# One shared order of turns replaced by an order for each engine, in a block-quantized transformer layer on eight cores

## The diff under test

Every engine gets a string of its own, in which each letter is one operation or a few. Empty turns are gone, and pieces that held several operations are split into single ones. GpSimd and SyncE, which issue the transfers, have a new letter `P`: a wait for rounded weight blocks (GpSimd) or for added other tiles (SyncE). The bias row of the output projection is loaded at the start to partition 32 of the tile that has the value bias in partition 0. The logarithm of a softmax denominator waits for the denominators' matmuls (`s_den`) and no more for the mixture's that follow them.

```diff
-ORDER = (
-    "JWWIIWIJIbIWWIaIabacdeabfafoWobhIcbhadWWefbfJaaoavbcIbmdoamghaechfqqarfJrdvgeuubbWqrmqorquahfoorqrbf"
...
-def take_turns(chains):
-    for c in ORDER:
-        if c in chains:
-            next(chains[c])
+ORDERS = {
+    "sync": (
+        "JJJJPPmuuuuumuuuuumPPuuuuuPmPPuPuPuuuPPmuPPuPuuuuumPuPPPPuumuPuPPuPPuuuuuummmuuummnmuuumnnmmn"
+    ),
+    "gpsimd": (
+        "ffffgggggWWWWWWWWWWWWWWWWWWffffggPPPPPPfgfgffPfPfPgffgkgkPgPgPqppggggPgPPPgxPggggPPPPPkxPPkkPPpp"
+        "zzpPzPpPpzpzpzpzzPpzppzpzpzPpPpp"
+    ),
+    "tensor": (
+        "oooooggoooqqqqqqqqgoooogooooqqqqqqooqqooggooooqqqgoooqqqqqoooogogkqqqqqqkqqkggkggkkgkxxyxkkyykyx"
...
+    "vector": (
+        "acaacaaaacaaceaaeaeeaaccmmmmmcmmmcmmcmmmuuuuuuuuuuummmmmmmmmmmmmuuuuuuuuauaumuamaacaaeaemaaamamm"
...
+    "scalar": (
+        "bbbdbdffddffhhbhhbvvbbvbbvvrrrrvrrrrvddffvhdhdffvhbhbbbrbrbrddrffrrbhrbrvhddvffhhdvrdbffrrhdbrdd"
...
+def take_turns(engine, chains):
+    for c in ORDERS[engine]:
+        next(chains[c])
...
 # sync
+            def pace():
+                for k in range(NSTEP):
+                    E.wait_ge(s_add, k + 1)
+                    yield
 # gpsimd
+                E.dma_start(out=brow[0:1], in_=bv_in).then_inc(s_brow, 16)
                 yield
+                E.dma_start(out=brow[32:33], in_=bo_in).then_inc(s_brow, 16)
+                yield
...
-                        E.dma_start(out=brow, in_=bo_in)._wait_ge(s_value, NSLOT).then_inc(s_brow, 16)
+                        E.wait_ge(s_value, NSLOT)
                         load_xa(2)
...
+            def pace():
+                for n in range(len(JOBS)):
+                    E.wait_ge(s_round, add_done(n))
+                    yield
 # tensor, mix
                     for par in range(2):
-                        E.matmul(psS[64 * par:64 * par + 64, :], ones64[0:M, :], eTs[k][0:M, par, :],
-                                 start=True, stop=True)
+                        ins = E.matmul(psS[64 * par:64 * par + 64, :], ones64[0:M, :], eTs[k][0:M, par, :],
+                                       start=True, stop=True)
+                    ins.then_inc(s_den, 1)
+                    yield
...
 # vector, mix
+                    E.wait_ge(s_mix, n + 1)
                     E.tensor_tensor(out=oT_at(s, m, 0, 512), in0=psV, in1=rTs[n % 2], op=ALU.mult)._wait_ge(s_rden, 2 * n + 2).then_inc(s_oT, 1)
 # scalar, reciprocals
-                    E.activation(out=rTs[k], in_=psS, func=ACT.Ln)._wait_ge(s_mix, n + 1).then_inc(s_rden, 1)
+                    E.activation(out=rTs[k], in_=psS, func=ACT.Ln)._wait_ge(s_den, n + 1).then_inc(s_rden, 1)
+                    yield
                     E.activation(out=rTs[k], in_=rTs[k], func=ACT.Exp, scale=-1.0)._wait_ge(s_rden, 2 * n + 1).then_inc(s_rden, 1)
```

More of the change, by code:

```diff
@@ L133, in take_turns @@
-def take_turns(chains):
-    for c in ORDER:
-        if c in chains:
-            next(chains[c])
+ORDERS = {
[8 more added lines that the diff above has]
+        "oooooggoooqqqqqqqqgoooogooooqqqqqqooqqooggooooqqqgoooqqqqqoooogogkqqqqqqkqqkggkggkkgkxxyxkkyykyx"
+        "kxkyyykxykyxkygxkkkyyggxggyykykxyygkxyykxkgkkgkyygkxkyygkkkxyykyxkyykxkxkykyykxkyykxykyxkkkyypxy"
+        "ypxyypxyypxpyypyxypxyypxyypxyypxyppxpypppyypxyypxyypyypypppppppppppp"
+    ),
+    "vector": (
+        "acaacaaaacaaceaaeaeeaaccmmmmmcmmmcmmcmmmuuuuuuuuuuummmmmmmmmmmmmuuuuuuuuauaumuamaacaaeaemaaamamm"
+        "eemmmmmmmcuucacuauuauaaccaeeuuuuauamamaaccaeeamammmmkakmaaamceemmcmamauauaauaucaceaeeauauauukuuc"
+        "caeuceaacckmmmmmmuakcaeecmkmukemukmkmkmmkkukuuuuuuummmmmuuummmykykmmkmmmykacacykaeamcmkckakamuce"
+        "mumucakcayuccacaeuaeaceuukckmymukaeamcyuukcyukakaemcakccamucmukeemymukukcacamymkemumkmykukukkuku"
+        "uyukykmmkmmmmkmuukyukykkymmkmmmymkkukuumukuuuuuyuuuyuupmpymummmmpypuymumumpypuuyuuuupypuuyuuzupn"
+        "pmpnmpnunmnmpmpymmmpypuuyzumupypuypypppnnpnpnnuzupupupupuuuupuppp"
+    ),
+    "scalar": (
+        "bbbdbdffddffhhbhhbvvbbvbbvvrrrrvrrrrvddffvhdhdffvhbhbbbrbrbrddrffrrbhrbrvhddvffhhdvrdbffrrhdbrdd"
+        "brdrffrrhhkhdbdbrbrdddrdrbbrdrdvvrrbbvddxxyyvvkkxyyxvyxyybbyxdvdbbyxdbdbybdbdbbdkxddbdbvyyykdyxd"
+        "bbyyxdydvxbbbbdyddydybbvxdydyxyykkxyyvxvxvyyyyxyyvxyyxyykxyyxyvyxyzvxyyyvzxyyxzyyxyyxyyzxzvnxvzy"
+        "yzvyyzxyzyzxyyxyyzyyznzzzzzzz"
+    ),
+}
@@ L465, in norm2 @@
                     yield
-                    yield
-                    yield
                     turn_x2(0, u)
                     yield
-            take_turns({"J": first_loads(), "m": gathers(), "u": rounded(), "n": norm2()})
+            def pace():
+                for k in range(NSTEP):
+                    E.wait_ge(s_add, k + 1)
+                    yield
+            take_turns("sync", {"P": pace(), "J": first_loads(), "m": gathers(), "u": rounded(), "n": norm2()})
             load_x2(2)
@@ L542, in first_weights, with other_tiles, own_tiles @@
                     yield
-                E.dma_start(out=brow, in_=bv_in).then_inc(s_brow, 16)
+                E.dma_start(out=brow[0:1], in_=bv_in).then_inc(s_brow, 16)
                 yield
-            def next_other():
+                E.dma_start(out=brow[32:33], in_=bo_in).then_inc(s_brow, 16)
+                yield
+            def other_tiles():
                 for k in range(NSTEP):
-                    if k + 5 < NSTEP:
-                        load_other(k + 5)
+                    load_other(k)
                     yield
-            def next_own():
+            def own_tiles():
                 for t in range(16):
-                    if t + 4 < 16:
-                        load_own(t + 4)
+                    load_own(t)
                     yield
             def value_weights():
[L559 to L562, removed]
+                E.dma_start(out=WA, in_=wv_in.rearrange("(j p) n -> p j n", p=128))._wait_ge(s_query, 32).then_inc(s_WA, 16)
+                yield
             def load_sel(s):
@@ L573, in prep @@
                 load_sel(0)
+                yield
                 for s in range(NSLOT):
-                    for _ in range(4):
-                        yield
                     if s == NSLOT - 1:
                         E.dma_start(out=WB, in_=wo_in.rearrange("(j p) n -> p j n", p=128))._wait_ge(s_key, NSLOT).then_inc(s_WB, 16)
-                    yield
-                    yield
-                    for _ in UNITS[s]:
                         yield
-                        yield
-                    yield
                     if s == 0:
@@ L587, in prep @@
                         load_sel(1)
-                    yield
+                        yield
                     if s == NSLOT - 1:
-                        E.dma_start(out=brow, in_=bo_in)._wait_ge(s_value, NSLOT).then_inc(s_brow, 16)
+                        E.wait_ge(s_value, NSLOT)
                         load_xa(2)
+                        yield
                         load_xa(3)
-                    yield
-                    yield
+                        yield
             def scores():
[L597 to L601, removed]
+                for s in range(2, NSLOT):
+                    E.wait_ge(s_score, 8 * (s - 1))
+                    load_sel(s)
                     yield
@@ L614, in next_xa @@
             def next_xa():
[L615 to L619, removed]
-                    yield
-                    if t % 4 == 3 and t < 15:
-                        yield
-            take_turns({"I": first_tiles(), "W": first_weights(), "g": next_other(), "f": next_own(),
+                for t in range(12):
+                    E.wait_ge(s_xm[t % 4], 16 * (t // 4 + 1))
+                    E.wait_ge(s_sq, t + 1)
+                    load_xa(t + 4)
+                    yield
+            def pace():
+                for n in range(len(JOBS)):
+                    E.wait_ge(s_round, add_done(n))
+                    yield
+            take_turns("gpsimd", {"P": pace(), "W": first_weights(), "g": other_tiles(), "f": own_tiles(),
                         "q": value_weights(), "k": prep(), "x": scores(), "p": project(), "z": next_xa()})
@@ L752, in prep @@
                                      start=(j == 0), stop=False)
-                        ins = E.matmul(ps[R, :], orow[:, 0:32], brow[:, 512 * hf:512 * hf + 512],
+                        ins = E.matmul(ps[R, :], orow[0:1, 0:32], brow[0:1, 512 * hf:512 * hf + 512],
                                        start=False, stop=True)
+                        if hf == 0:
+                            yield
                     ins.then_inc(s_value, 1)
-                    yield
                     yield
@@ L823, in project @@
                                      start=(m == 0), stop=False)
-                        if t == 0 and hf == 0:
-                            E.wait_ge(s_brow, 32)
-                        ins = E.matmul(ps, orow, brow[:, 512 * hf:512 * hf + 512], start=False, stop=True)
```

(19 more changed lines are left out.)

109 lines of the change are left out of this document (33 added, 76 removed).

## What the kernel has to compute

```
def attention(x, Wq, bq, Wk, bk, Wv, bv, Wo, bo):      # x: 2 x 8192 x 1024, already normalized
    summary = mean of x over the 64 tokens that end at each position 0, 64, 128, ...
    q = x @ Wq + bq ; k = summary @ Wk + bk ; v = summary @ Wv + bv      # 16 heads of 64
    scores = q k^T / 8, masked to summaries that end at or before the token
    return softmax(scores) v @ Wo + bo
def block_quant(v):            # blocks of 32 along the last dimension share an exponent
    e = floor(log2(max|v|)) ; scale = 2**(e - 3) ; return round(v / scale) * scale
def lowprec_linear(x, w, b):   return block_quant(x) @ block_quant(w).T + b
x = x + attention(layernorm(x), ...)
x = x + lowprec_linear(gelu(lowprec_linear(layernorm(x), w_fc, b_fc)), w_proj, b_proj)
```

## The kernel as it stood

| what | us |
|---|---|
| median of 3 executions | 899.71 (898.04 to 956.63) |
| the profiled execution | 897.59, span 896.0 on the slowest core (886.7 to 896.0 over the cores) |
| TensorE busy | 758.8 (85%) |
| VectorE busy | 673.3 (75%) |
| ScalarE busy | 408.4 (46%) |
| GpSimd busy | 81.6 (9%) |
| moved by DMA | 124.60 MB, mean 139 GB/s |

### Its profile

The page is one execution under the profiler, slowest core; times in us unless marked ns, Lnnn a source line. Parts: engine busy times, 40 slices in busy tenths (PEclk is TensorE's granted clock), DMA queues, the critical chain, the costliest instruction groups (busy, mean ns, idle before and its releaser), DMA issues.

```text
span 896.0 us, 13475 instructions; the slowest of 8 cores (886.7 to 896.0 us)
## 1 busy us (share of the span) xinstructions
PE 758.8 (85%) x4852; PEld 424.2 (47%) x4852; DVE 673.3 (75%) x977; ACT 408.4 (46%) x660; POOL 81.6 (9%) x129
## 2 busy tenths in 40 slices
PE   0288868378787978868788999999999999999998
PEld 0033323123333322223474868476584865848645
DVE  1466868758898885989889799969598695985840
ACT  1488967346865576656442526043150421504200
POOL 3121110001000101011000001010000100001010
PEclk9999989566575689889899999999999999999999
DMA  8999998999439696887792024232131321213041
GB/s 197 234 239 263 187 235 189 208 202 230 122 120 221 203 298 212 263 242 261 195 302 99 24 48 72 47 61 58 24 72 25 65 54 24 51 22 49 1 88 54
DMA packets 60448, 124.60 MB, mean 139 GB/s; under 512 B 22488, under 2 KB 29024, under 8 KB 56288
## 3 DMA queue, kind: packets, MB, share of 16 engines
q0 software_dynamic: 22384, 54.80, 30.9%
q1 hardware_dynamic: 38000, 68.94, 25.1%
HBM read 112.45 MB, written 25.17 MB: 154 GB/s over the span
## 4 chain that ended last, share of the span: by engine, by line
PE 59%; DVE 15%; DMA 13%; issue 5%; ACT 5%; SPq 2%; POOL 1%; DVEq 0%; ACTq 0%; POOLq 0%
PE psX L874 11%; PE psY L874 11%; PE psOT L855 11%; PE psV L855 6%; PE psS L855 6%; DMA xs<-xoth 4%; DMA WA<-wv_in 3%; PE psY L686 3%; PE psOT L751 2%; SPq L430 2%; DMA wst<-wfc_in 2%; DMA gat<-gat 2%; DMA wpq_scr<-uq 2%; DVE nmf L1066 2%; DVE wfcT L1033 2%
## 5 line engine op out<-in xcount | busy, mean ns | idle before, releaser
L874 PE MATMUL psX<-wpT,hq 128*128 128x512 bf16 x448 | 134.1, 381 | 3.2 <-DVE hq L1184 3.2
L874 PE MATMUL psY<-wpT,hq 128*128 128x512 bf16 x448 | 133.8, 380 | 0.0
L1157 DVE TENSOR_REDUCE hpart<-h 128x256 f32<-128x1024 f32 x56 | 107.9, 1927 | 11.1 <-ACT h L1424 10.6
L1424 ACT ACTIVATE h<-psV,bfc 128x256 f32<-128x256 f32 x64 | 30.3, 473 | 187.8 <-PE psV L855 187.7
L855 PE MATMUL psOT<-xqT,wfcT 128*128 128x256 bf16 x896 | 107.0, 273 | 0.0
L855 PEld LDWEIGHTS psOT<-xqT,wfcT 128*128 128x128 bf16 x896 | 87.7, 98 | 10.1
L686 PE MATMUL psY<-lnT,WA 128*128 128x512 bf16 x256 | 63.4, 400 | 18.8 <-ACT lnT L1297 14.8
L1183 DVE TENSOR_TENSOR hq<-h,hM 128x1024 bf16<-128x1024 f32 x64 | 78.0, 1218 | 1.8 <-DVE hM L1165 1.8
L855 PE MATMUL psV<-xqT,wfcT 128*128 128x256 bf16 x512 | 67.2, 275 | 6.3 <-DMA xqT<-xq1a 5.9
L1424 ACT ACTIVATE h<-psOT,bfc 128x256 f32<-128x256 f32 x112 | 52.8, 472 | 38.6 <-PE psOT L855 38.6
L874 PEld LDWEIGHTS psX<-wpT,hq 128*128 128x128 bf16 x448 | 43.9, 98 | 55.2 <-issue 4.4
(11 more groups left out here) (166 smaller groups left out, 1263.6 us busy)
## 6 DMA issues: line engine op xcount, KB each, us to landing
wst<-wfc_in SPq DMA_DIRECT2D x16, 1024.0 KB, 8.2
wst<-wpj_in SPq DMA_DIRECT2D x16, 1024.0 KB, 9.8
xs<-xoth POOLq DMA_DIRECT2D x24, 512.0 KB, 11.9
xr<-xown POOLq DMA_DIRECT2D x16, 512.0 KB, 9.1
wpq_scr<-uq SPq DMA_DIRECT2D x16, 512.0 KB, 8.2
xt<-y SPq DMA_DIRECT2D x16, 512.0 KB, 4.0
wpT<-wpq_scr SPq DMA_DIRECT2D x16, 512.0 KB, 8.0
y<-ob POOLq DMA_DIRECT2D x28, 256.0 KB, 4.8
```

The costliest lines, as they stand in the source:

```text
L874: return E.matmul(ps.rearrange("p (c n) -> p c n", n=64), hq[(8 * g + e // 4) % 12][:, e % 4, 128 * u:128 * u + 128], wpT[:, 8 * hf:8 * hf ...
L1157: E.tensor_reduce(out=dst, in_=h[:, 4 * c:4 * c + 4, :].rearrange("p e t -> p t e"), axis=AXX, op=ALU.max, apply_absolute_value=True)._wai ...
L1424: E.activation(out=h[:, e, :], in_=fbank[b][:, 0:256], func=ACT.Gelu, bias=bfc[:, e:e + 1])._wait_ge(s_fc1, NE * of + e + 1).then_inc(s_ge ...
```

## Timing with the edit

The kernel now needs 1.1% more time.

The kernel became slower: 910.31 us as a median of 4 executions (906.38 to 969.59), beside 899.08 us of the kernel before (898.04 to 956.63), a ratio of 1.0113 with a 95% interval of 1.0094 to 1.0132. The profiled execution took 906.38 us, its span on the slowest core 904.8 us (893.3 to 904.8 over the cores). Single executions some 6% longer belong to disturbed runs and are left out of the ratios.

The account below looks back on a forecast made before the run. Transfers (376 us) and the start were to keep the first 448 us above about 390; 12 us at the start and 8 in the middle, less 2 of new waits, gave about 18 us off: 882 us, between 858 and 912.

Parts of the forecast that it names:

- a quarter of the 72 us: First 448 us: share of the time above 376 us of transfers that the new orders give back, about 18 us.
- 12 us at the start: Start of the kernel: own tiles' loads come first, shortening the chain's 31.5 us wait for the first tile by perhaps 12 us.
- 8 us in the middle: Middle of the first 448 us: early rounding, unqueued VectorE operations, no 3.2 us bias wait and an earlier logarithm save 8 us.
- 2 us of new waits: GpSimd's queue waits for rounded blocks and SyncE's for added tiles before issuing, costing some 2 us.
- The rival: Queries and attention: query weights land behind nine tiles' loads, attention starts late on a slow clock, about 918 us; over 2% slower 0.21.

## Afterwards

### Why the prediction was wrong

The kernel was to take 882 us, 18 us less, and took 910.31 beside 899.08 (1.0113, 1.0094 to 1.0132): the wrong direction, though the range of 858 to 912 us held the time.

**The cause.** The new orders put operations whose data weren't there ahead of operations that were ready, on engines that go through their program strictly in order. ScalarE had the magnitudes of weight blocks 3 and 4 ahead of the first drains of queries (its copies out of TensorE's result buffers). It stood 19.6 us for the load of block 3, which was issued only at 65.4 us, once block 0 was rounded, and 5.8 us for a buffer that a store still held; TensorE, whose result buffers were full, stood 26.3 us. VectorE had the maxima of blocks 3 to 5 and the rounding of 3 and 4 ahead of the statistics of own tile 4. The tile landed near 69 us and was taken at 104.0 us, and TensorE stood another 16.1 us for the patterns that are scaled by these statistics. Between 40 and 160 us TensorE worked 57 us instead of 93, and the last query came 50 us later.

Shown: with the statistics and drains moved ahead of those blocks, to a place where the tiles had landed, and the same loads, the ratio was 1.0048 (1.0029 to 1.0066) against 1.0101 (1.0084 to 1.0119), both without the waits `P` that GpSimd and SyncE got (the pacing waits). That is some 5 of the 9 us that the change lost without them. The other 4 us or so weren't isolated. In that kernel the stops were shorter or had moved, and not gone: 9.1 us for drains, 9.5 us for patterns, and a new one of 18.6 us for patterns that VectorE made only behind the rounding of blocks 6 to 8. All of TensorE's waits between 40 and 210 us add up to 49.6 us before the change, 67.1 after it, 69.4 without the pacing waits and 65.1 with tiles and drains moved. So the rest may be more of the same, but this is argued, not shown.

**The step that failed: idle time was booked as a reserve.** The sum took a quarter of the 72 us by which the first 448 us exceed the transfers' busy time, since no engine was full. But a fixed order gives idle time back only if each operation stands where its data come. The share of the transfers went from 0.84 down to 0.81, and TensorE's waits between 40 and 210 us grew from 49.6 to 67.1 us. The clue was in the diff, unread: thirteen `m` and eight `u` (maxima and rounding of blocks) directly ahead of the tiles' statistics in VectorE's string, and `vv` (magnitudes of blocks) ahead of `rrrr` (drains of queries) in ScalarE's. A block's chain is load, magnitudes, gather, rounding, store; the trace after has pieces of 8.7 us for a gather and 17.4 us for a store of it on the chain that ended last.

**12 us at the start: wrong in sign.** Own tiles were issued first, which was to shorten a piece of 31.5 us on the chain that ended last by 12 us. That piece was misread: it is the load of a pair of other tiles (the third, issued at 7.9 us), not of an own tile. In the kernel after the chain has the second pair there, with 26.4 us. The first four own tiles did land 6.0 to 12.0 us after issue (before 15.7 to 28.2), by 15.4 us at the latest, but VectorE's string takes the first pair of other tiles ahead of them: it stood 22.5 us for that, its first statistics came at 23.9 us, 9.1 us later than before, and queries began at 54.0 us instead of 52.0. GpSimd issues all pieces of the query and key weights between 7 and 16 us, and TensorE first reads the key weights at 193.8 us. Own tiles issued behind them took 33.3 us (median) from issue to landing, where it was 8.3 us before. With only the load order changed (and the bias row and logarithm, which moved no time) the kernel took 914.13 us, 1.0171 (1.0153 to 1.0189), and VectorE stood 25.9 us for the fifth own tile and 22.8 us for the first pair of other tiles. The Trainium skill, page "DMA: Bandwidth & Descriptors", section "Two DMAs through the same engine are not ordered", says that within one queue of one DMA engine descriptors start in order, though they are pipelined. The trace agrees: tiles of 512 KB issued on GpSimd's queue behind 4 MB of weights landed behind them.

**The load order isn't the whole cause either.** With the old load order under the new orders (and no pacing waits) own tiles landed 5.0 to 12.6 us after issue, and VectorE still took tile 4 at 100.6 us; TensorE stood 22.1 and 16.1 us in the same two places, and the time was 926.49 us, 1.0303 (1.0274 to 1.0332). So these stops come from the engines' orders. The two parts don't add: loads alone 1.7%, orders alone 3.0%, both 1.0%. The 3.0% aren't the price of the other engines' orders by themselves: GpSimd's old string, too, stood behind loads that couldn't be issued yet, and issued key weights until 185 us.

**8 us in the middle: not got there.** The bias row's wait did vanish from the chain, and the logarithm did start sooner: put into the old order by themselves, these two parts cut ScalarE's wait for the logarithm from 26.3 to 13.7 us, and the time was 0.9993 (0.9978 to 1.0009). So that wait didn't bind. More blocks were rounded early, as foreseen: the third block's addition starts at 70.3 us (before 102.9) and the ninth's at 141.5 (before 164.0). But that work stood ahead of tiles and drains, and the queries paid for it.

**2 us of new waits: nothing that could be measured.** 1.0101 (1.0084 to 1.0119) without them, 1.0113 with them.

**The rival was half right.** The prediction's strongest way to the other side was that the query weights land behind nine tiles' loads, so that queries and with them the attention come late, on a granted clock of 0.64, for 918 us. Queries were late by 50 us, but not by their weights: TensorE stood 9.7 us for these, and the first query moved by 2 us. The clock between 160 and 320 us was 0.75. The price was smaller, because what follows had slack: the last scores came 9.0 us later, the projection took 87 instead of 119 us, and the second layer began 6.7 us later. TensorE's work from 320 to 448 us grew from 100 to 115 us, which is the delay taken up.

**What didn't work as a test.** With the tiles' statistics moved ahead of block 0 the kernel got slower still (1.0203, 1.0174 to 1.0231): tile 4 wasn't there before 68.7 us, VectorE stood 13.5 us for it, the rounding of block 0 moved from 63.0 to 79.7 us, and TensorE stood 18.1 and then 37.2 us for drains. An order with tiles and blocks in turns gave 1.0254 (1.0230 to 1.0278) with the burst and 1.0436 (1.0419 to 1.0454) with the old loads, with stops for drains of 26.6 and 29.9 us further down. Order is judged against landing times, not by which kind of work goes first, and a stop that is moved away in one place has to be looked for in the next.

### What to carry to other kernels

An order for an engine that runs in sequence is read against the times at which its inputs land: for each operation at the head of the list, ask what it waits for and what ready work stands behind it. Bulk loads that are needed late don't go into a queue ahead of small loads that are needed soon. A low busy share of all engines isn't time that a new order gives back by itself; name the wait that it removes, and the operation that will be ready in its place.

### What the runs showed of the hardware

- An own tile of 512 KB landed 8.3 us (median) after issue in the old load order and 33.3 us after it behind the burst of weights. It was late in the queue, and the queue was slow as well: from 40 to 60 us the transfers moved 171 GB/s at a busy share of 1.09, before 215 GB/s at 1.06. From 60 to 80 us they moved 277 GB/s, before 253. So a busy share of 1 is no rate by itself; which transfers made it slow wasn't tested.
- The granted clock fell with TensorE's idleness: 0.55 between 60 and 80 us, where it had no matmul at all, and 0.77 in the next 20 us, in which it worked 12.1; before it was 0.97 and 0.95 with 16.8 and 18.4 us of work. So a stop for data is followed by matmuls at less than the full clock.
- A delay of 50 us at the last query arrived as 6.7 us at the second layer. The last query is no good measure of the time across kernels: with the load order alone changed it came at 169.4 us and the ratio was 1.0171, with the drains moved it came at 197.0 us and the ratio was 1.0048. The start of the second layer went with the time: 436.2 us before, 439.2 with the drains moved, 448.0 with the load order alone changed, and 470.2 (ratio 1.0303) with the old load order under the new orders.
